# A hybrid block on eight cores: chunk two's norm and route spread over the expert steps

## The diff under test

The norm and the route of chunk two, which ran before step 0 and in steps 2 to 5, are cut into pieces over steps -1 to 6, and their transposes move from step 0 to step 2 and their logits from step 1 to step 3. Chunk two's normed product, its output matmul and its residual add come after the first route. Six `keep_warm` matmuls come before the transposes of the third norm; other counts of them fall. The two key projections come in steps 14 and 15 and VectorE applies their bias and angle in one operation each, where ScalarE and GpSimd did so after the steps. Seven sums of the experts (steps 1, 2, 4, 5, 6, 11 and 12) are VectorE's, not GpSimd's. For each chunk, the last steps' sums were and remain VectorE's where they were.

```diff
 def down(pe, n):
+            if n == 1:
+                pe.wait_ge(S["ax"], NC)
...
-        def summed(pool, n):
+        BESIDE_CHAINS = (1, 2, 4, 5, 6, E + 3, E + 4)
+
+        def summed(engine, ops, n):
...
-            if 0 < e <= POOLED[j]:
-                pool.wait_ge(S["prod"], n + 1)
+            if 0 < e <= POOLED[j] and (n in BESIDE_CHAINS) == (ops is nc.vector):
+                engine.wait_ge(S["prod"], n + 1)
...
 def f_tensor_steps(pe, first, count, beside):
-                if n + 2 < end:
+                if n + 2 < end and n + 2 != E:
                     gate_rows(pe, n + 2)
...
                 beside(n)
+                if n + 2 == E:
+                    gate_rows(pe, E)
...
 def f_vector_steps(dve, first, count, beside):
-                if n + 2 < end:
+                if n + 2 < end and n + 2 != E:
                     gated(dve, n + 2)
                 if n > first:
                     product(dve, n - 1)
+                if n > first + 1:
+                    summed(dve, nc.vector, n - 2)
                 beside(n)
+                if n + 2 == E:
+                    gated(dve, E)
+            summed(dve, nc.vector, end - 2)
...
-        def b_bias(act, i):
-            nc.scalar.activation(ROPE[0][i], (K_BANK[0], KS_BANK[0])[i], ACT.Identity, bias=col(BIAS[0][i])).then_inc(S["kb"], 1)
-        def b_angle_beside(pool, i):
-            nc.gpsimd.tensor_tensor(ROPE[0][i], ROPE[0][i], (SIN if i else COS)[:, 0:C], ALU.mult).then_inc(S["t0"], 1)
...
-        WARM = {... "route_0": 9, "gates_0": 4, ...}
+        WARM = {... "route_0": 4, "gates_0": 0, ...}
...
 @block.scalar: scalar_beside
-                if n == 0:
+                if n == 2:
                     whole(act, 3, TURN_BANK[3])
-                if n == 2:
+                if n == 3:
                     f_exp(act, 1)
-                if n == 5:
+                if n == 6:
                     f_gates(act, 1)
...
-                if n == E + 6:
+                if n == E + 5:
                     whole(act, 4, TURN_BANK[4])
...
 @block.tensor
             pe.wait_ge(S["gates"], 5 * NC)
+            keep_warm(pe, TURN_BANK[2], 6)
             turn(pe, 2, TURN_BANK[2])
             a_variances(pe, 1)
-            a_bias(pe, 1)
             pe.wait_ge(S["ld_f"], 2 * 16)
             f_logits(pe, 0)
...
             f_shared_up(pe, 0, 0)
+            a_bias(pe, 1)
+            f_shared_up(pe, 0, 1)
             a_spread(pe, 1)
-            f_shared_up(pe, 0, 1)
-            a_out(pe, 1)
+            keep_warm(pe, BANK[2], WARM["route_0"])
+            f_gate_turn(pe, 0)
             f_shared_down(pe, 0)
-            keep_warm(pe, BANK[6], WARM["route_0"])
-            f_gate_turn(pe, 0)
             keep_warm(pe, BANK[6], WARM["gates_0"])
...
-            pe.wait_ge(S["ax"], NC)
             def keys_beside(n):
-                if n == 0:
+                if n == -1:
+                    a_out(pe, 1)
+                if n == 2:
                     pe.wait_ge(S["t1"], NC)
-                    keep_warm(pe, TURN_BANK[3], 11)
                     turn(pe, 3, TURN_BANK[3])
-                if n == 1:
+                if n == 3:
                     f_logits(pe, 1)
-                if n == 5:
+                if n == 6:
                     pe.wait_ge(S["ctr"], NC)
-                    keep_warm(pe, GTURNB[1], 11)
+                    keep_warm(pe, GTURNB[1], 7)
                     f_gate_turn(pe, 1)
...
-                if n == E + 6:
+                if n == E + 5:
                     turn(pe, 4, TURN_BANK[4])
+                if n == E + 6:
+                    b_use(pe, 0, 0)
                 if n == E + 7:
-                    b_use(pe, 0, 0)
+                    b_use(pe, 0, 1)
...
 @block.vector
             route = f_route(dve, 0)
-            some(route, 3)
+            some(route, 5)
+            f_shared_mult(dve, 0, 0)
+            run(route)
+            f_shared_mult(dve, 0, 1)
             a_normed(dve, 1)
-            f_shared_mult(dve, 0, 0)
-            some(route, 3)
-            f_shared_mult(dve, 0, 1)
-            a_add(dve, 1)
-            run(route)
-            f_shared_add(dve, 0)
-            dve.wait_ge(S["ax"], 2)
...
             def keys_beside(n):
                 if n == -1:
+                    f_shared_add(dve, 0)
+                    a_add(dve, 1)
+                    dve.wait_ge(S["ax"], 2)
+                    some(norm_1, 3)
+                if n == 0:
+                    some(norm_1, 6)
+                if n == 1:
                     run(norm_1)
-                if n == 2:
-                    some(route, 2)
-                if 3 <= n < 5:
+                if n == 3:
+                    some(route, 3)
+                if n == 4:
                     some(route, 4)
                 if n == 5:
+                    some(route, 4)
+                if n == 6:
                     run(route)
...
-                if E + 3 <= n < E + 6:
-                    some(pieces, 6)
-                if n == E + 5:
+                if E + 2 <= n < E + 4:
+                    some(pieces, 7)
+                if n == E + 4:
                     run(pieces)
+                if n == E + 6:
+                    b_angle(dve, 0, 0)
+                if n == E + 7:
+                    b_angle(dve, 0, 1)
```

More of the change, by code:

```diff
@@ L688, in program @@
         SUMS_TO = [sum(POOLED[:j]) for j in range(3)]
-        def summed(pool, n):
+        BESIDE_CHAINS = (1, 2, 4, 5, 6, E + 3, E + 4)
+        def summed(engine, ops, n):
             j, e = n // E, n % E
             w = CW[j]
-            if 0 < e <= POOLED[j]:
-                pool.wait_ge(S["prod"], n + 1)
+            if 0 < e <= POOLED[j] and (n in BESIDE_CHAINS) == (ops is nc.vector):
+                engine.wait_ge(S["prod"], n + 1)
                 if e > 1:
-                    pool.wait_ge(S["y"], SUMS_TO[j] + e - 1)
-                nc.gpsimd.tensor_tensor(Y[:, j % 2, 0:w], Y[:, j % 2, 0:w], PRD[:, e % 2, 0:w], ALU.add).then_inc(S["y"], 1)
+                    engine.wait_ge(S["y"], SUMS_TO[j] + e - 1)
+                ops.tensor_tensor(Y[:, j % 2, 0:w], Y[:, j % 2, 0:w], PRD[:, e % 2, 0:w], ALU.add).then_inc(S["y"], 1)
         def summed_last(dve, n):
@@ L727, in f_tensor_steps @@
             gate_rows(pe, first)
-            keep_warm(pe, BANK[7], WARM["inputs_2" if first else "inputs_0"])
+            keep_warm(pe, BANK[7] if first else BANK[6], WARM["inputs_2" if first else "inputs_0"])
             gate_rows(pe, first + 1)
@@ L783, in b_use @@
             if w == 0 and i:
-                pe.wait_ge(S["kb"], 1)
+                pe.wait_ge(S["t"], 1)
             nc.tensor.matmul(bank, WB[:, at + i, :], x, start=True, stop=True).then_inc(S["use"], 1)
@@ L826, in b_angle @@
             dve.wait_ge(S["use"], ANGLES * w + (i + 1 if w < NC else 2))
+            if w == 0 and i == 0:
+                dve.wait_ge(S["z"], NC)
             dve.wait_ge(S["ld_t"], 4 * 16)
@@ L830, in b_angle @@
                                            ).then_inc(S["t"], 1)
-        def b_bias(act, i):
-            act.wait_ge(S["use"], i + 1)
-            nc.scalar.activation(ROPE[0][i], (K_BANK[0], KS_BANK[0])[i], ACT.Identity, bias=col(BIAS[0][i])).then_inc(S["kb"], 1)
-        def b_angle_beside(pool, i):
-            pool.wait_ge(S["kb"], i + 1)
-            pool.wait_ge(S["ld_t"], 4 * 16)
-            nc.gpsimd.tensor_tensor(ROPE[0][i], ROPE[0][i], (SIN if i else COS)[:, 0:C], ALU.mult).then_inc(S["t0"], 1)
         def b_value_rows(dve, p):
@@ L850, in b_rotate @@
             n = B_W[w]
-            engine.wait_ge(S["t" if w else "t0"], ANGLES * max(w, 1))
+            engine.wait_ge(S["t"], ANGLES * (w + 1))
             ops.tensor_tensor(ROPE[w][2][:, 0:n], ROPE[w][0][:, 0:n], ROPE[w][1][:, 0:n], ALU.add).then_inc(S[f"rot{w}"], 1)
@@ L1102, in program @@
         block = ctx.enter_context(nc.Block())
-        WARM = {"x": 0, "mix": 0, "norm_2": 8, "route_0": 9, "gates_0": 4, "inputs_0": 4, "parts_3": 5, "norm_5": 33, "parts_5": 8,
+        WARM = {"x": 0, "mix": 0, "norm_2": 8, "route_0": 4, "gates_0": 0, "inputs_0": 4, "parts_3": 5, "norm_5": 33, "parts_5": 8,
                 "rows_first": 56, "sums": 2, "heads": 3, "turned": 3, "norm_6": 17, "parts_6": 4, "route_2": 12, "gates_2": 3, "inputs_2": 3, "hidden_2": 2}
@@ L1166, in _ @@
             for n in range(NC * E):
-                summed(pool, n)
-            b_angle_beside(pool, 0)
-            b_angle_beside(pool, 1)
+                summed(pool, nc.gpsimd, n)
             for w in (0, 2):
@@ L1226, in scalar_beside @@
                     f_shared_gate(act, 1, 1)
-                if n == E + 6:
+                if n == E + 5:
                     whole(act, 4, TURN_BANK[4])
             f_scalar_steps(act, 0, NC * E, scalar_beside)
-            b_bias(act, 0)
             pick_features(act)
-            b_bias(act, 1)
             nc.scalar.preload_act_table(ACT.Exp)
@@ L1339, in _ @@
             f_turn_sum(pe, 1)
```

(3 more changed lines are left out.)

## The program it belongs to

```
x = x + attn_a(layernorm(x))     # projections, scan over time, group norm, gate, W_out
x = x + ffn(layernorm(x))
x = x + attn_b(layernorm(x))     # q, k, v, rotary angles, softmax, W_o
x = x + ffn(layernorm(x))

def ffn(xt):                      # 8 experts, the best 2 of each position
    scores = softmax(xt @ gate_w.T)
    top_vals, idx = top_k(scores, 2);  weights = scores at idx
    xs = xt * weights
    y = 0
    for e in range(8):
        h = silu(xs @ w1[e].T + b1[e])
        x2 = h @ w2[e].T + b2[e]
        x3 = xs @ w3[e].T + b3[e]
        y = y + sum over the two choices of x2 * x3 * (idx == e)
    z = (silu(xt @ sw1.T) * (xt @ sw2.T)) @ sw3.T
    return y + z
```

## Baseline

| | before |
|---|---|
| median of 3 runs (us) | 267.14 |
| lowest, highest (us) | 266.18, 269.16 |
| the profiled execution: its own time, its slowest core's span (us) | 267.97, 265.8 |
| spans of the eight cores (us) | 261.1 to 265.8 |
| PE busy (share of the span) | 237.1 us (89%) |
| DVE | 158.8 us (60%) |
| ACT | 103.1 us (39%) |
| POOL | 35.5 us (13%) |
| chain that ended last | PE 59%, DVE 18%, DMA 9% |
| granted clock, slowest core; the others | 0.972; 0.985 to 0.987 |

### Its profile

The page is one execution under the profiler, slowest core; times in us unless marked ns, Lnnn a source line. Parts: engine busy times, 40 slices in busy tenths (PEclk is TensorE's granted clock), DMA queues, the critical chain, the costliest instruction groups (busy, mean ns, idle before and its releaser), DMA issues.

```text
span 265.8 us, 3971 instructions; the slowest of 8 cores (261.1 to 265.8 us)
## 1 busy us (share of the span) xinstructions
PE 237.1 (89%) x1440; PEld 145.9 (55%) x1440; DVE 158.8 (60%) x388; ACT 103.1 (39%) x197; POOL 35.5 (13%) x35
## 2 busy tenths in 40 slices
PE   0299997979998999999999997959999989999993
PEld 0187764666643533533389696635544433589662
DVE  5887597294539644379488712919877720065433
ACT  1626132101333233234432230026787878602441
POOL 8000000000012331033252340000000000000041
PEclk9999997599999999999999999979999999999999
DMA  5269100026200000000000675844000000000000
GB/s 133 69 185 280 71 0 0 0 72 149 59 1 0 0 2 0 0 0 0 2 1 0 150 185 133 187 154 87 0 4 0 3 0 2 0 2 1 0 1 21
DMA packets 10986, 13.00 MB, mean 49 GB/s; under 512 B 969, under 2 KB 8954, under 8 KB 10746
## 3 DMA queue, kind: packets, MB, share of 16 engines
q1 hardware_dynamic: 9895, 12.28, 18.3%
q10 hardware_dynamic: 1072, 0.47, 0.7%
HBM read 7.86 MB, written 3.08 MB: 41 GB/s over the span
## 4 chain that ended last, share of the span: by engine, by line
PE 59%; DVE 18%; DMA 9%; SPq 4%; ACT 4%; issue 4%; POOL 0%; ACTq 0%; DVEq 0%
PE BKP L639 6%; PE BK L989 6%; PE BKP L314 4%; PE BK L1019 4%; PE BKP L941 4%; DMA q_parts<-PRTQ 3%; PE BK L663 3%; PE BKP L629 3%; DMA QH<-NGM 3%; SPq L892 2%; DMA WA<-in_w_a 2%; PE BKP L663 2%; DVE PRD L683 2%; PE BK L629 2%; PE BK L610 2%
## 5 line engine op out<-in xcount | busy, mean ns | idle before, releaser
L950 DVE TENSOR_REDUCE MR<-BKP 128x1 f32<-128x1024 f32 x32 | 38.0, 1220 | 22.3 <-PE BKP L941 22.3
L697 POOL TENSOR_TENSOR Y<-Y,PRD 128x512 f32<-128x512 f32 (+1 forms) x17 | 18.9, 1112 | 207.1 <-DVE PRD L683 207.1
L620 DVE TENSOR_TENSOR XM<-BK,XF 128x512 f32<-128x512 f32 (+1 forms) x24 | 14.4, 601 | 30.3 <-PE BKP L639 24.5
L989 PE MATMUL BK<-QH,SCR 128*128 128x256 bf16 x128 | 24.8, 284 | 4.7 <-DMA QH<-NGM 3.1
L314 PE MATMUL BKP<-CONST 128*128 128x128 f32 x232 | 28.8, 277 | 0.0
L314 PEld LDWEIGHTS BKP<-CONST 128*128 128x128 f32 x232 | 27.3, 192 | 1.5 <-issue 1.1
L639 PE MATMUL BKP<-XM,WEXP 128*128 128x512 f32 (+1 forms) x48 | 23.6, 573 | 0.0
L314 PEld LDWEIGHTS BK<-CONST 128*128 128x128 f32 x190 | 22.6, 192 | 1.8 <-issue 1.0
L997 ACT ACTIVATE X3S<-BK 128x512 f32<-128x512 f32 x32 | 18.6, 596 | 11.8 <-PE BK L989 11.4
L314 PE MATMUL BK<-CONST 128*128 128x128 f32 x190 | 22.7, 275 | 0.0
L989 PEld LDWEIGHTS BK<-QH,SCR 128*128 128x128 bf16 x128 | 9.8, 99 | 21.9 <-ACT X3S L997 6.2
(11 more groups left out here) (212 smaller groups left out, 386.5 us busy)
## 6 DMA issues: line engine op xcount, KB each, us to landing
SCR<-QH SPq DMA_DIRECT2D x1, 1760.0 KB
k_parts<-PRT SPq DMA_DIRECT2D x4, 288.0 KB, 4.2
k_parts<-PRT SPq DMA_DIRECT2D x2, 576.0 KB, 8.5
SCR<-k_parts SPq DMA_DIRECT2D x4, 288.0 KB
SCR<-k_parts SPq DMA_DIRECT2D x2, 576.0 KB
X<-in_x SPq DMA_DIRECT2D x2, 256.0 KB, 5.3
COS<-in_cos SPq DMA_DIRECT2D x1, 512.0 KB, 6.5
SIN<-in_sin SPq DMA_DIRECT2D x1, 512.0 KB, 6.2
```

What stands on the lines that cost most here:

```text
L620: nc.vector.tensor_tensor(XM[:, n % 2, 0:CW[j]], GATEB[:, 0:CW[j]], cols(XF, j), ALU.mult).then_inc(S["xm"], 1)
L697: nc.gpsimd.tensor_tensor(Y[:, j % 2, 0:w], Y[:, j % 2, 0:w], PRD[:, e % 2, 0:w], ALU.add).then_inc(S["y"], 1)
L950: nc.vector.tensor_reduce(MR[:, r % 2, u % UNITS:u % UNITS + 1], MXB[u % 2][:, :, :], AX.XY, ALU.max).then_inc(S["mr"], 1)
L989: last = nc.tensor.matmul(SCB[s % 2][:, i * OW:(i + 1) * OW], keys(h, kt * P, P), QH[:, h * OW:(h + 1) * OW], start=True, stop=True)
```

## Expected

The prediction took the profiled core as bound by TensorE and, where TensorE waits, by VectorE. Savings of 4.6 + 2 + 2 + 1.5 + 0.5 = 10.6 us, less 1 us for other cores and fuller VectorE, gave 257.5 us, range 253.5 to 262.0.

## Timing with the edit

Run time went down by 3.5%.

| | before | after |
|---|---|---|
| median (us) | 267.41, 4 runs | 257.85, 4 runs |
| lowest, highest (us) | 266.18, 269.16 | 257.21, 259.38 |
| the profiled execution: its own time, its slowest core's span (us) | 267.97, 265.8 | 259.38, 257.6 |
| spans of the eight cores (us) | 261.1 to 265.8 | 251.3 to 257.6 |

The ratio is 0.9646, 95% interval 0.9577 to 0.9716: 9.6 us faster.

The account below looks back on a forecast made before the run.

Parts of the forecast that it names:

- Six matmuls fill TensorE's idle stretch before the third norm's transposes: Before the experts, up to the first route: filling the idle stretch keeps TensorE's clock at the upper level, saving 4.6 us.
- The first route no longer waits behind three VectorE operations of chunk two, and fewer warm-up matmuls stand before the steps: Before the steps: route one skips three VectorE operations of about 0.69 us each, with fewer warm-ups; about 2 us saved.
- Spreading the norm saves about 2 us: First to second expert step: the whole second norm no longer comes between; about 2 us saved, its transposes remaining.
- GpSimd's sums run in those steps, so I take them for the cause: Three steps with the second route: GpSimd sums stall VectorE; moving five sums to VectorE saves 1.5 us of 2.9.
- Keys drawn into the last steps and fewer GpSimd operations beside the third norm: Last steps and third norm: earlier keys and less GpSimd work save about 0.5 us, the norm's warm-up matmuls unchanged.
- The way to slower: Seven steps: VectorE delays TensorE about 1 us each, clock falls again, about 270 us; slower by over 1% given 0.04.

## Looking back

### Why the prediction was right in its total and not in all of its parts

The kernel went from 267.41 to 257.85 us; 257.5 was forecast. The stages named here are stretches of TensorE's timeline, on the median of the eight cores: the lead, from the third norm's transposes to the first expert matmul, and then from one expert step's first matmul to another's. Between the third norm's transposes and those behind the steps 9.84 us were gained, and nothing after them (119.55 and 119.73 us). The main cause is twofold: the lead fell from 20.75 to 15.40 us, and chunk two's norm left the stretch between the first two steps, which fell from 5.87 to 2.45 us. Together these are 8.77 of the 9.84 us.

- **Six matmuls fill TensorE's idle stretch before the third norm's transposes. "If the clock stays at the upper level, ten microseconds of work shrink by 0.46 x 10 = 4.6 us".** The mechanism held and the condition held only for some cores. In the lead all eight cores of the kernel before lost the upper level of TensorE's granted clock, and so did all eight of the changed kernel without the six. Over the profiles of all kernels that have these matmuls, 31 of 48 cores kept it: one of eight in the changed kernel's own profile, but seven of eight in each of two kernels whose code in the lead is the same (norm and route in their old places; the seven sums back on GpSimd). The cost was sized well for the profiled core: the lead in its old order takes 17.48 us at the upper level and took 22.01 us there, so 4.53 us; on most cores it was 3.27 us. In the changed kernel's profile a fall still cost 0.65 us, so 2.6 us were gained on most cores and 3.9 us against the slowest. Taken out of the changed kernel, the six were worth 3.3 us of the lead on the median core, and 2.9 us of the time (261.44 us); put into the kernel before, 3.3 us of the lead and 2.4 us of the time (ratio 0.9912). The slowest of eight cores sets the time.
- **The first route no longer waits behind three VectorE operations of chunk two, and fewer warm-up matmuls stand before the steps: about 2 us.** The mechanism held, and measured 2.73 us: with the old order before the steps put back alone, the lead at the upper level was 17.48 us instead of 14.75. The nine warm-up matmuls, put back alone, cost 1.01 us of it.
- **"Spreading the norm saves about 2 us".** The mechanism held, the size did not: the stretch from step 0 to step 1 fell by 3.42 us, and with norm and route in their old places it was 6.20 us, 3.75 more than after. The step was priced against a later step with its logits, 3.75 us, but the first one has no third product of a step before it and takes 2.45 us.
- **"GpSimd's sums run in those steps, so I take them for the cause"** of the second route's 2.9 us in steps 3 to 6, **"1.5 us saved"**. This step failed. The stage fell by 3.29 us, and step 6 to 7 rose by 3.05 us: the wait for the route and its gates was moved. With norm and route in their old places and the sums on VectorE, the stage still took 13.24 us against 14.11, so the sums were 0.87 us of it. Of the five sums that were moved in these steps only those of steps 1 and 2 fall into this stage: two of the three stalls went, but the sums themselves then stood in VectorE's chain, with the route's own operations and the products, from step 3 to step 6. With the seven sums alone back on GpSimd, the steps were 0.9 us longer, 0.4 of it in steps 8 to 15, which the prediction did not name.
- **"Keys drawn into the last steps and fewer GpSimd operations beside the third norm: about 0.5 us, since its warm-up matmuls are unchanged."** By the stages, 0.98 us less behind step 15 and 0.44 us more in steps 8 to 15 make 0.54 us, and the 33 warm-up matmuls (7.37 us) are what the transposes behind them wait for. The keys were not tried alone; 0.40 us of the 0.54 belongs to the sums in steps 8 to 15, so little is left for the keys.
- **The way to slower**, VectorE holding back every step and the clock falling again, did not come: from step 0 to step 6 TensorE has no pause in the chain, and the granted clock was 1.00 in the steps on all eight cores.

So the total came out within 0.4 us partly by luck, as errors cancel: on the median core of the changed kernel's profile the clock gave 2.0 us less than forecast and the sums 0.6 us less, the order 0.7 and the norm 1.4 to 1.8 us more. One thing is open: what decides, core by core, whether the clock falls. The same kernel without the six matmuls showed leads of 15.4, 18.7 and 20.2 us side by side.

### What to carry to other kernels

Cut the trace into stages between matmuls that both kernels have, on all cores: the step stages here repeat to 0.03 us, while the program's time moves by 2 us with its slowest core. One profile shows the clock of one execution: with the same code in the lead, one of eight cores kept the upper level in one kernel's profile and seven of eight in two others. A wait on a side chain that is spread over more steps may only be moved: look one step behind the one that became shorter. Look also for work of a later step that stands ahead of the current one on TensorE: here the route's wait and the gates of step 8 stand ahead of step 7, which needs neither, and the stretch from step 6 to step 7 takes 6.41 us for 3.36. No run moved them behind step 7, so what that would give is not shown.

### What the runs showed of the hardware

On the slowest core of the kernel before, TensorE was idle for 0.47 and 1.57 us between 38 and 42 us, and the granted clock fell to 0.50 at about 43 us. With six matmuls in the second of these idle stretches it still fell on seven cores in the changed kernel's profile, at 45 to 46 us, in the first matmuls of the shared expert, behind 2.3 us of transposes and of matmuls that write 16 and 8 columns each, with TensorE counted as busy throughout. On another core it did not fall, behind the same work. Without the six, one program had cores with mean clocks of 0.66 and 0.89 over the same work, 20.22 and 15.37 us. The Trainium skill (TensorE: Matmul & The Clock Gate, What's actually happening) has two states of this clock, 1.2 and 2.4 GHz; the trace agrees: single microseconds inside these stretches show 0.50 and 1.00.

A VectorE operation of 0.17 to 0.19 us took 1.25 to 1.27 us when a GpSimd sum of about 1.26 us had begun 0.05 us before it. Seven sums take VectorE 0.68 us each, 4.8 us in all, and still the steps are 0.9 us shorter with them there, by the run with the seven back on GpSimd.
